# Shorter warming, reordered loads and copies, and the last two routes back to back in a two-layer LoRA and mixture kernel

## The diff under test

The warming is eight float32 matmuls of 128 columns in place of two of 512 and one of 256, and its memset covers 128 columns. On the load queues, two LoRA rows move from ScalarE's to SyncE's, up0 goes behind the third load of x, and up1 and bias go behind the mix weights. On ScalarE and VectorE the splits of up0 move behind the first route, and those of up1 and bias behind most of batch 0's work; the copy of batch 0's transposed y comes ahead of the mix copies. TensorE runs the second LoRA product ahead of the first delta. At the end, the exponentials of the last two routes are back to back, and the last `hw_transpose` comes ahead of the delta and low-rank products of the batch before.

```diff
-    WARM = (512, 512, 256)
+    WARM = 8
@@ SyncE
             load_x(0)
+            load_x(1)
+            load_lora(sp, 4)
+            load_lora(sp, 5)
+            load_x(2)
             sp.dma_start(up0f[:], up0_dram).then_inc(up0_in, 16)
-            load_x(1)
             load_lora(sp, 6)
             load_lora(sp, 7)
-            load_x(2)
             load_x(3)
+            load_cond(0)
+            load_cond(1)
+            load_mix(0)
+            load_mix(1)
             sp.dma_start(up1f[:], up1_dram).then_inc(up1_in, 16)
-            load_cond(0)
             sp.wait_ge(pads_set, 7)
             for row in (U0, U0 + 32):
                 sp.dma_start(biasf[row:row + 1], bias1_dram).then_inc(bias1_in, 16)
-            load_cond(1)
-            load_mix(0)
-            load_mix(1)
@@ ScalarE
-            for b in (0, 2, 3, 4, 5):
+            for b in (0, 2, 3):
                 load_lora(act, b)
...
             left_fold(0)
-            act.wait_ge(up0_in, 16)
-            copy(up0h[:], up0f[:]).then_inc(up0_hi, 1)
             left_A(1)
             h0_copy(0)
             h0T_copy(0)
             left_A(2)
-            left_A(3)
...
             exp0(0)
+            act.wait_ge(up0_in, 16)
+            copy(up0h[:], up0f[:]).then_inc(up0_hi, 1)
+            left_A(3)
             hw0T_copy(0)
-            act.wait_ge(up1_in, 16)
-            copy(up1h[:], up1f[:]).then_inc(up1_hi, 1)
             act.wait_ge(up0_lo, 1)
             copy(up0b[0:U0], up0l[0:U0]).then_inc(up0b_lo, 1)
-            act.wait_ge(bias1_in, 32)
-            copy(up0b[U0:2 * U0], biasf[U0:2 * U0]).then_inc(bias1_hi, 1)
             h0_copy(1)
+            x_hi(1)
             cond_hi(1, 0)
             h0T_copy(1)
             cond_hi(1, 1)
-            x_hi(1)
             y_copy(0)
             exp0(1)
+            yT_copy(0)
             act.wait_ge(mix1_in[0], 16)
             mix_hi(slice(0, K // 2 * CA))
             mix_hi(slice(K // 2 * CA, K * CA))
-            yT_copy(0)
             act.wait_ge(mix1_in[1], 16)
             mix_hi(slice(K * CA, K * M1))
             hw0T_copy(1)
             hw0T_copy(2)
             y_copy(1)
+            act.wait_ge(bias1_in, 32)
+            copy(up0b[U0:2 * U0], biasf[U0:2 * U0]).then_inc(bias1_hi, 1)
+            act.wait_ge(up1_in, 16)
+            copy(up1h[:], up1f[:]).then_inc(up1_hi, 1)
             exp1(0)
...
             exp1(NB - 2)
+            exp1(NB - 1)
             hwT_hi(NB - 2)
-            exp1(NB - 1)
             hwT_hi(NB - 1)
@@ VectorE
-            nc.vector.memset(warm[:], 0.0).then_inc(warm_zero, 1)
+            nc.vector.memset(warm[:, 0:P], 0.0).then_inc(warm_zero, 1)
...
             own(0)
-            (wait up0_hi; up0l = up0f - up0h)
...
             route0(0)
+            (wait up0_hi; up0l = up0f - up0h)
             lora_B(1)
             hw0T_low(0)
             x1_early(0)
             x1_early(1)
             own(1)
-            (up1l, and the low part of the bias row)
             cond_lo(1, 0)
             cond_lo(1, 1)
             x_lo(1)
             route0(1)
+            (wait mix1_hi 3; mix1l tail)
             hw0T_low(1)
             hw0T_low(2)
             x1_pair(1)
             route1(0)
-            (wait mix1_hi 3; mix1l tail)
+            (up1l, and the low part of the bias row)
@@ TensorE
-            for n in WARM:
-                mm(bank[5][:, 0:n], warm[:, 0:P], warm[:, 0:n], start=True, stop=True)
+            for _ in range(WARM):
+                mm(bank[5][:, 0:P], warm[:, 0:P], warm[:, 0:P], start=True, stop=True)
...
             q0_batch(6)
+            lora_product(1)
             for c in range(2):
                 delta0_half(0, c)
-            lora_product(1)
             q0_batch(7).then_inc(x0_done, 1)
...
             mix_second(NB - 1)
+            hw_transpose(NB - 1)
             add_delta0(NB - 2)
             low_rank(NB - 2)
-            hw_transpose(NB - 1)
             add_delta0(NB - 1)
             low_rank(NB - 1, each=True)
```

More of the change, by code:

```diff
@@ L483, in _ @@
             own(0)
-            dve.wait_ge(up0_hi, 1)
-            TT(up0l[0:U0], up0f[0:U0], up0h[0:U0].bitcast(fp32), ALU.subtract).then_inc(up0_lo, 1)
             def route(r, logits, nb, e, tie, chain, at, top_ready, ex_ready, b):
@@ L629, in _ @@
             route0(0)
+            dve.wait_ge(up0_hi, 1)
+            TT(up0l[0:U0], up0f[0:U0], up0h[0:U0].bitcast(fp32), ALU.subtract).then_inc(up0_lo, 1)
             lora_B(1)
@@ L634, in _ @@
             own(1)
+            cond_lo(1, 0)
+            cond_lo(1, 1)
+            x_lo(1)
+            route0(1)
+            dve.wait_ge(mix1_hi, 3)
+            tail = slice(K * CA, K * M1)
+            TT(mix1l[:, tail], mix1f[:, tail], mix1h[:, tail].bitcast(fp32), ALU.subtract).then_inc(mix1_lo[1], 1)
+            hw0T_low(1)
+            hw0T_low(2)
+            x1_pair(1)
+            route1(0)
             dve.wait_ge(up1_hi, 1)
@@ L639, in _ @@
             TT(up0b[at], biasf[at], up0b[at].bitcast(fp32), ALU.subtract).then_inc(bias1_lo, 1)
[L640 to L650, removed]
             for b in range(1, NB - 2):
```

## The program it belongs to

```python
# x: (8, 128, 512) float32; one LoRA slot and one weight matrix chosen per batch
def cond0(x):                      # base product plus LoRA of the batch's slot
    return x @ W.T + b + 2.0 * ((x @ As[slot0]) @ Bs[slot0])
def ffn0(z):                       # 4 experts of rank 16, top 2 gates
    g = softmax(top2(z @ Wr.T))
    return 4.0 * sum_e(g[e] * ((z @ A0[e].T) @ B0[e].T))
def cond1(x):                      # a 512x512 matrix chosen per batch
    return x @ V[slot1].T
def ffn1(y):                       # base product, plus 8 experts of rank 16, top 2
    p = top2(softmax(y @ Wg.T)); p = p / sum(p)
    return y @ Wb.T + bb + sum_e(p[e] * ((y @ A1[e].T) @ B1[e].T))
x = x + ffn0(cond0(x))
x = x + ffn1(cond1(x))
```

## Baseline

| | before |
|---|---|
| median of 3 runs | 98.40 us (98.36 to 98.54) |
| profiled execution | 98.32 us, span 96.5 us |
| TensorE busy | 91.5 us, 95% of the span |
| VectorE / ScalarE / GpSimd busy | 61.0 / 38.9 / 7.4 us |
| TensorE on the chain that ended last | 87% |
| DMA traffic | 18.46 MB, mean 191 GB/s |
| granted TensorE clock, mean | 0.996 |

### One profiled run, no edit

One profiled execution on the slowest core, in us unless ns is written; L12 is line 12 of the kernel. 1 busy time (PEld: TensorE's weight loads), 2 busy tenths in 40 slices (PEclk: granted clock), 3 DMA queues, 4 the chain that ended last, 5 costly groups with the idle time before them and its releaser, 6 DMA issues.

```text
span 96.5 us, 1660 instructions
## 1 busy us (share of the span) xinstructions
PE 91.5 (95%) x556; PEld 78.5 (81%) x556; DVE 61.0 (63%) x172; ACT 38.9 (40%) x79; POOL 7.4 (8%) x15
## 2 busy tenths in 40 slices
PE   3999999999989999999999999999999999999960
PEld 2489989984656795699899889989989988999950
DVE  2010608397991686899995988778678754375470
ACT  0006640818595452802950790573277015121010
POOL 7300000000008910000000000000000000000000
PEclk9999999999999999999999999999999999999998
DMA  2999999999999940089956900200020020020006
GB/s 20 383 356 326 377 412 423 418 405 423 392 377 329 404 182 7 0 251 399 338 213 177 370 7 0 108 1 0 0 109 0 7 109 0 0 109 3 0 7 211
DMA packets 5774, 18.46 MB, mean 191 GB/s; under 512 B 644, under 2 KB 1924, under 8 KB 4742
## 3 DMA queue, kind: packets, MB, share of 16 engines
q1 hardware_dynamic: 3892, 16.07, 44.2%
q10 hardware_dynamic: 1874, 2.29, 6.7%
HBM read 16.26 MB, written 2.10 MB: 190 GB/s over the span
## 4 chain that ended last, share of the span: by engine, by line
PE 87%; DVE 5%; ACT 4%; issue 1%
PE bank L840 8%; PE bank L842 8%; PE bank L841 8%; PE bank L704 7%; PE bank L764 5%; PE bank L784 5%; PE bank L686 5%; PE bank L847 5%; PE bank L777 5%; PE bank L691 4%; PE bank L834 3%; PE bank L787 2%; PE bank L780 2%; PE bank L753 2%; PE bank L819 2%; PE bank L754 2%
## 5 line engine op out<-in xcount | busy, mean ns | idle before, releaser
L840 PE MATMUL bank<-mix1h,yTh 128*128 128x256 f32 (+1 forms) x52 | 16.3, 313 | 0.0
L566 DVE TENSOR_TENSOR cond1l<-cond1f,cond1h 128x1024 fp32r<-128x1024 f32 x12 | 14.6, 1224 | 2.6 <-ACT cond1h L341 2.6
L842 PE MATMUL bank<-mix1h,yTl 128*128 128x256 f32 (+1 forms) x52 | 16.1, 309 | 0.0
L841 PE MATMUL bank<-mix1l,yTh 128*128 128x256 f32 (+1 forms) x52 | 16.0, 308 | 0.0
L341 ACT CAST cond1h<-cond1f 128x1024 fp32r<-128x1024 f32 x12 | 12.6, 1048 | 0.3 <-DMA cond1f<-cond_dram 0.3
L382 ACT ACTIVATE ex<-lg,top 128x8 f32<-128x8 f32 x8 | 2.4, 302 | 20.7 <-DVE top L502 20.7
L841 PEld LDWEIGHTS bank<-mix1l,yTh 128*128 128x128 f32 x52 | 9.8, 189 | 0.0
L840 PEld LDWEIGHTS bank<-mix1h,yTh 128*128 128x128 f32 x52 | 9.8, 189 | 0.0
L842 PEld LDWEIGHTS bank<-mix1h,yTl 128*128 128x128 f32 x52 | 9.8, 188 | 0.0
L704 PE MATMUL bank<-left,xT 128*128 128x84 f32 x64 | 8.1, 277 | 0.0
L704 PEld LDWEIGHTS bank<-left,xT 128*128 128x128 f32 x64 | 7.5, 192 | 0.2
(11 more groups left out here) (100 smaller groups left out, 175.6 us busy)
## 6 DMA issues: line engine op xcount, KB each, us to landing
cond1f<-cond_dram SPq DMA_DIRECT2D x8, 1024.0 KB, 7.8
xT<-xT_dram SPq DMA_DIRECT2D x4, 512.0 KB, 6.4
xn<-xn_dram SPq DMA_DIRECT2D x4, 512.0 KB, 8.7
out_dram<-out_sb ACTq DMA_DIRECT2D x7, 256.0 KB, 2.0
mix1f<-mix_dram SPq DMA_DIRECT2D x1, 784.0 KB, 11.6
head<-head_dram SPq DMA_DIRECT2D x1, 512.0 KB, 4.3
mix1f<-mix_dram SPq DMA_DIRECT2D x1, 512.0 KB, 12.4
head<-head_dram SPq DMA_DIRECT2D x1, 392.0 KB, 3.5
```

Source lines behind the costliest of these rows:

```text
L566: TT(cond1l[p][:, ks], cond1f[b % 3][:, ks], cond1h[p][:, ks].bitcast(fp32), ALU.subtract).then_inc(cond1_lo, 1)
L840: mm(ps, yTh[b % 2][:, k], h[:, k], start=k == 0, stop=False, skip_group_check=True)
L841: mm(ps, yTh[b % 2][:, k], l[:, k], start=False, stop=False, skip_group_check=True)
L842: return mm(ps, yTl[b % 2][:, k], h[:, k], start=False, stop=k == K - 1, skip_group_check=True)
```

## Forecast, written ahead of the run

The prediction took TensorE, busy for 95% of the span, to bound the kernel. It summed 98.4 - 0.9 (front) - 0.1 (transposed y copy's wait) - 0.4 (end) = 97.0 us, range 96.3 to 98.1 us.

## On the chip

Change in run time: -1.1%.

The changed kernel takes 97.25 us (median of 4 executions, 97.07 to 97.41), the kernel before beside it 98.38 us (98.09 to 98.54): 0.9888 of the time before, with a 95% interval of 0.9856 to 0.992. Of the kernels in this document, 8 of 24 executions with the short warming and 2 of 33 with the long one took some 3 to 12 us more; a median given from here on is that of the others.

What follows compares the result with a forecast made beforehand.

Steps and rivals of the forecast that it cites:

- a sooner start of TensorE's work moves the end: Whole kernel: TensorE, busy 95% of the span, bounds it, so gain comes from starting its real work sooner.
- the shorter warming gives the front 0.9 us: Front: 1,024 warming columns take 3.7 us, 0.9 us less; fold begins near 4.8 us; front's gain put at 0.9 us.
- part of the fold at the lower clock takes back 0.2 us: Fold: some of it now runs before the clock rises, which takes back perhaps 0.2 us.
- the lead has to pass the LoRA rows and the copy of batch 0's transposed y: After the fold: two gates, LoRA rows landing sooner than 11.62 us and y copy's 0.33 us wait removed, 0.1 us kept.
- the front's lead has only those two waits to pass: Front to end: only the LoRA rows and the transposed y copy were named as gates for the 0.9 us gain.
- the later splits of up1 and bias fit in idle time: Up1 and bias work: moving it later puts it into idle time; given nothing in the sum.
- the end gives 0.4 us: Kernel's end: last exponential some 0.8 us sooner, last low-rank product, at 92.59 us before, about 0.4 us sooner.
- The adverse case: Fold: clock stays lower throughout, 4.24 us becomes some 7 us, ending 1.7 us later; about 99.6 us; chance of slower 0.10.

## Review

### Why the prediction was right in its total and wrong in where it comes from

The main cause of the measured 1.13 us is the end of the kernel together with the small rest of a large lead from the front. The end alone, in the kernel before, brought 98.23 us down to 97.59 us. The front had TensorE 2.04 us ahead by 29 us, but 1.49 us of that were lost to one VectorE instruction; with that instruction put back to its old place, behind the first layer-1 route, the kernel took 95.74 to 95.77 us in place of 97.25 us.

- **That a sooner start of TensorE's work moves the end: held.** From the delta product at 31.85 us to the last mix products the lead stays at 0.55 to 0.56 us, with no other wait between.
- **That the shorter warming gives the front 0.9 us: right as a duration, but no lead by itself.** The warming fell from 4.63 to 3.78 us and started 0.40 us sooner, and the fold began at 4.65 us. But with the new warming alone the kernel took 98.22 us against 98.23 us: TensorE then waited for ScalarE's copies of the LoRA rows of batches 2 and 3, which ended at 12.24 us, and the first LoRA correction came 0.21 us sooner than before. With the new load and copy orders and the old warming it came 0.07 us later than before, and with both 1.14 us sooner (each in one traced execution). The loads put forward are what lets the lead through. What the warming is worth in the time of the changed kernel stays open: with the old warming it took 97.39 us against 97.25 us between medians, and 98.06 us against 97.07 us between the executions with a trace.
- **That part of the fold at the lower clock takes back 0.2 us: it went the other way in the profiled execution.** The fold took 3.90 us after 4.24 us, and its weight loads were at 192 ns from about 4.7 us on, where the kernel before still loaded at 333 ns to about 6.9 us. In an execution of the kernel before with the new warming alone the fold took 4.10 us. The size of this term is not fixed by the kernel.
- **That the lead has to pass the LoRA rows and the copy of batch 0's transposed y: held.** ScalarE had its LoRA rows at 10.92 us in place of 11.62 us; TensorE gave 0.45 us of its lead there (1.59 to 1.14 us). The 0.33 us of waiting for the transposed y copy are gone, and the lead grew by 0.49 us at that place, where 0.1 us had been allowed. The second LoRA product put ahead of the first delta, which the sum left out, filled the wait for hw0T and gave 0.30 us (1.14 to 1.44 us).
- **The step that failed: that the front's lead has only those two waits to pass.** There was a third. The change also moved VectorE's split of the mix tail (the last columns of layer 1's mix weights), from behind the first layer-1 route to ahead of the low part of hw0T, and the prediction spoke only of the up1 and bias work that changed places with it. At the new place it waited for ScalarE's third mix copy until 28.90 us and then ran beside GpSimd's splits of the other mix columns, for 2.17 us in place of 1.22 us. TensorE stood idle for 1.36 us behind it. With the two engines' splits one after the other and the order kept, VectorE took 1.22 us, TensorE waited 0.42 us and the kernel took 96.28 to 96.43 us: some 0.9 us came from the two at once, the rest from the order.
- **That the later splits of up1 and bias fit in idle time: held.** ScalarE still sits idle for 2.66 us before the next exponential, and nothing on TensorE waits for these splits.
- **That the end gives 0.4 us: right mechanism, sized too small.** The last exponential starts at 87.40 us in place of 89.21 us; less the 0.56 us by which all of TensorE's work was ahead there, that is 1.25 us sooner, where 0.8 us had been forecast. The last low-rank product no longer waits. The end gave 0.57 us between the traces (0.56 us ahead at the last mix products, 1.13 us at the last low-rank product) and 0.64 us when it was the only change to the kernel before (97.59 against 98.23 us).

So the forecast of 97.0 us lay close to 97.25 us by luck, because errors of both signs met: the front led by 2.04 us where some 1.0 us was forecast, kept 0.55 us of it, and the end gave 0.2 us more.

The adverse case, that the whole fold stays at the lower clock and the time becomes about 99.6 us (99.7 us by its own terms), did not come in the four timed executions of the changed kernel. A profiled execution of the kernel before with the new warming alone showed it: the fold took 6.93 us, as the forecast of some 7 us had it, but the lower level lasted to about 27 us and the execution took 106.73 us, some 8.5 us more than the median of that kernel, where the forecast had the fold end 1.7 us later. Two kernels with the changed kernel's front, which differ from it only in when the mix tail or GpSimd's columns are split, took 106.96 to 107.80 us in 3 of their 8 executions. These have no trace, and that they are the same case is not shown; but four executions are too few to say that the changed kernel is free of it.

### What to carry to other kernels

When a front is made faster, follow the first result through every engine's list to the next product that needs it: an instruction moved ahead of another on a quiet engine becomes the bottleneck once the lead reaches it, as the mix tail's split did for 1.36 us. Do not put two-input SBUF work on VectorE ahead of an urgent instruction while GpSimd works on SBUF operands; here that made 1.22 us into 2.17 us. And shortening a stage at the start pays only when the loads that the next stages wait for come sooner too: alone the shorter warming left the time where it was (ratio 0.9999).

### What the hardware showed that was not expected

The clock of TensorE did not rise at a set point. With the same warming from 1.07 us on, the fold took 3.90 us in the profiled execution of the changed kernel and 4.10 us in one of the kernel before with the new warming. In another execution of that last kernel, of 106.73 us, it took far longer. Its timeline:

```profile
1.07 3.78 PE L686 MATMUL bank<-warm 128*128 128x128 f32 x16 [1.07 <-DVE warm L450]
...
4.65 6.93 PE L691 MATMUL bank<-head 128*128 128x68 f32 x32
```

In that trace TensorE was busy without a gap from 1.07 us to 27 us, and its loads of weights still took 333 ns at 26 us and fell to 202 ns only by 27.4 us; the 333 ns are the pace of the lower level, 1.2 GHz (192 ns are the usual length once the clock has risen, as in the changed kernel's fold), while the granted clock reads 1.00 in every stretch. The column of the granted clock does not show this level; the duration of a weight load does. The Trainium skill, page "TensorE: Matmul & The Clock Gate", section "Part 1: The HAM clock gate", says that the number of first matmuls at the lower clock differs from run to run of one kernel. The traces agree that it differs: 4.10 and 6.93 us for the same fold of one kernel. Of the ten longer executions named in the section on the result, six took 106.73 to 107.80 us at a granted clock of 1.00, all with the short warming (6 of 24 executions, against none of 33 with the long one); the one with a trace is among them. The other four, two with either warming, took 100.99 to 104.41 us at a granted clock of 0.93 to 0.97, and none has a trace. So the short warming may bring the long stretch about, but that was not tested: no run here separates the warming's length from chance or from the chip's own condition.
